# Gate logits of a mixture-of-experts layer by token tile between the tile products, and ranks by accumulated bf16 products

## The edit

The gate logits are made tile by tile, with the turned token tile as the weights and the 8 columns of gate_w moved, so that the tokens come out on the partitions, all in one bank. The turns and gate products of tiles 0 to 4 stand between the products of tiles 6 to 9. The second group of the normalisation is split into tiles 5 to 8 and tile 9. The copy of the logits to SBUF and the turning back are gone. The two 0/1 matrices are copied to bf16 by ScalarE; one product with the first and ten with the second, whose right side is one tile's choice repeated for all later tiles, accumulate the ranks in one bank. The experts' bases are made by additions shifted by 1, 2 and 4. The store of rows_d goes out in three groups instead of two.

```diff
+NORMS = (((0, 5), (5, 10)),
+         ((0, 5), (5, 9), (9, 10)),
...
         def turn_bank(which, i):
-            return (7, 2)[i % 2] if which == 0 else (7, 5)[i >= 6 and i % 2] if which == 3 else (6 if which == 1 else 0) + i % 2
+            return (7, 2)[i % 2] if which == 0 else (7, 5)[i >= 6 and i % 2] if which == 3 else (6 if i < 5 or i % 2 else 0) if which == 1 else i % 2
...
-            behind = 1 if which == 3 and i <= 6 else 2
+            behind = 1 if which == 3 and i <= 6 or which == 1 and i <= 5 else 2
...
-                    turned = 0
+                    def gate_logits(i):
+                        if i == 0:
+                            pe.wait_ge(s_gate_w, 32)
+                        pe.wait_ge(s_evac, NT + i + 1)
+                        for b in range(KB):
+                            ins = nc.tensor.matmul(bank[0:TP, 7, i * E0:(i + 1) * E0], xn_c[:, b, i * TP:(i + 1) * TP], gate_w[:, b],
+                                                   start=b == 0, stop=b == KB - 1)
+                        return ins
+
+                    def between(place):
+                        if place < HALF:
+                            norm_turn(pe, 1, place, rows1)
+                        if 0 < place <= HALF:
+                            gate_logits(place - 1)
                     for i in range(NT):
-                        if i >= HALF + 2:
-                            for _ in range(2):
-                                if turned < HALF:
-                                    norm_turn(pe, 1, turned, rows1)
-                                    turned += 1
                         if i >= 2:
                             pe.wait_ge(s_outc, i - 1)
+                            if i >= 7:
+                                between(2 * (i - 7) + 1)
                             tile_products(i, graph_parts)
                         pe.wait_ge(s_qz, KB * min(len(CHUNKS), i * TP // CHUNKS[0][1] + 1))
+                        if 6 <= i < NT - 1:
+                            between(2 * (i - 6))
                         tile_products(i, attention_part).then_inc(s_out, 1)
-                    pe.wait_ge(s_gate_w, 32)
                     pe.wait_ge(s_outc, NT - 1)
-                    for c, (a, w) in enumerate(CHUNKS):
-                        while turned * TP < a + w:
-                            norm_turn(pe, 1, turned, rows1)
-                            turned += 1
-                        pe.wait_ge(s_evac, NT + (a + w) // TP)
-                        for b in range(KB):
-                            ins = nc.tensor.matmul(bank[0:E0, c, 0:w], gate_w[:, b], xn_c[:, b, a:a + w],
-                                                   start=b == 0, stop=b == KB - 1)
-                        ins.then_inc(s_lgc, 1)
+                    norm_turn(pe, 1, 5, rows1)
+                    for i in range(6, NT - 1):
+                        norm_turn(pe, 1, i, rows1)
+                        gate_logits(i - 1)
+                    gate_logits(NT - 2)
+                    norm_turn(pe, 1, NT - 1, rows1)
+                    gate_logits(NT - 1).then_inc(s_lgc, 1)
...
                     def _(pe):
-                        for c, (a, w) in enumerate(CHUNKS):
-                            pe.wait_ge(s_lgs, c + 1)
-                            for i in range(a // TP, (a + w) // TP):
-                                ins = nc.tensor.transpose(bank[0:TP, 6, i * E0:(i + 1) * E0], logits_c[:, i * TP:(i + 1) * TP],
-                                                          ident[0:E0, 0:E0])
-                        ins.then_inc(s_lg, 1)
+                        pe.wait_ge(s_mask16, 2)
                         pe.wait_ge(s_oh, 2)
-                        hot = m01[:].rearrange("p t e -> p (t e)")
-                        nc.tensor.matmul(bank[0:TP, 1, 0:NT * E0], before[0:TP, 0:TP], hot, start=True, stop=True)
-                        nc.tensor.matmul(bank[0:TP, 2, 0:NT * E0], ones[0:TP, 0:TP], hot, start=True, stop=True).then_inc(s_pre, 1)
+                        nc.tensor.matmul(bank[0:TP, 1, 0:(NT + 1) * E0], before_16, m01[:].rearrange("p t e -> p (t e)"),
+                                         start=True, stop=False)
+                        for i in range(NT):
+                            later = m01[:, i].unsqueeze(1).to_broadcast([TP, NT - i, E0])
+                            ins = nc.tensor.matmul(bank[0:TP, 1, (i + 1) * E0:(NT + 1) * E0].rearrange("p (t e) -> p t e", e=E0),
+                                                   ones_16, later, start=False, stop=i == NT - 1)
+                        ins.then_inc(s_pre, 1)
...
-                        for c, (a, w) in enumerate(CHUNKS):
-                            dve.wait_ge(s_lgc, c + 1)
-                            nc.vector.tensor_copy(logits_c[:, a:a + w], bank[0:E0, c, 0:w]).then_inc(s_lgs, 1)
+                        V.memset(m01[:, NT], 0.0)
+                        V.memset(sums_e[:], 0.0)
+                        V.memset(tbl[:], 0.0)
                         dve.wait_ge(s_gate_w, 32)
-                        dve.wait_ge(s_lg, 1)
-                        lg = bank[0:TP, 6, 0:NT * E0].rearrange("p (t e) -> p t e", e=E0)
+                        dve.wait_ge(s_lgc, 1)
+                        lg = bank[0:TP, 7, 0:NT * E0].rearrange("p (t e) -> p t e", e=E0)
...
-                        chain(V.memset(tot[:, 0], 0.0))
                         dve.wait_ge(s_pre, 1)
-                        for i in range(NT):
-                            chain(V.tensor_tensor(tot[:, i + 1], tot[:, i], bank[0:TP, 2, i * E0:(i + 1) * E0], ALU.add))
-
+                        ranks = bank[0:TP, 1, 0:(NT + 1) * E0].rearrange("p (t e) -> p t e", e=E0)
...
-                        chain(V.memset(tbl[:, 1, 0:1], 0.0))
-                        chain(V.memset(tbl[:, 0, E0:E0 + 1], 0.0))
-                        for e in range(E0):
-                            chain(V.tensor_tensor(tbl[:, 1, e + 1:e + 2], tbl[:, 1, e:e + 1], tbl[:, 0, e:e + 1], ALU.add))
+                        chain(V.tensor_copy(sums_e[:, 0, 4:], tbl[:, 0, 0:E0]))
+                        for step in range(2):
+                            here = sums_e[:, step]
+                            chain(V.tensor_tensor(sums_e[:, step + 1, 4:], here[:, 4:], here[:, 4 - 2 ** step:4 + E0 - 2 ** step], ALU.add))
+                        chain(V.tensor_tensor(tbl[:, 1, 1:], sums_e[:, 2, 4:], sums_e[:, 2, 0:E0], ALU.add))
                         V.tensor_copy(table_i[:], tbl[0:1]).then_inc(s_table, 1)
-                        pre = bank[0:TP, 1, 0:NT * E0].rearrange("p (t e) -> p t e", e=E0)
-                        chain(V.tensor_tensor(rank[:], tot[:, 0:NT], pre, ALU.add))
-                        chain(V.scalar_tensor_tensor(rank[:], over_t(tbl[:, 1, 0:E0]), float(SLOT), rank[:], ALU.mult, ALU.add))
+                        chain(V.scalar_tensor_tensor(rank[:], over_t(tbl[:, 1, 0:E0]), float(SLOT), ranks[:, 0:NT], ALU.mult, ALU.add))
...
                     def _(act):
+                        nc.scalar.copy(before_16, before[0:TP, 0:TP]).then_inc(s_mask16, 1)
+                        nc.scalar.copy(ones_16, ones[0:TP, 0:TP]).then_inc(s_mask16, 1)
                         act.wait_ge(s_oh, 1)
                         act_n.add(nc.scalar.activation(pr[:], pr[:], ACT.Exp))
```

More of the change, by code:

```diff
@@ L52 @@
 HALF = NT // 2
-LAST_NORMS = ((0, 5), (5, 8), (8, 10))
+NORMS = (((0, 5), (5, 10)),
+         ((0, 5), (5, 9), (9, 10)),
+         ((0, 5), (5, 10)),
+         ((0, 5), (5, 8), (8, 10)))
+NORMS_BEFORE = (0, 2, 5, 7)
 SUMMED = ((0, 2), (2, 8), (8, 10))
@@ L162, in norm_tiles @@
         def norm_tiles(which, c):
-            return slice(*LAST_NORMS[c]) if which == 3 else slice(c * HALF, (c + 1) * HALF)
+            return slice(*NORMS[which][c])
         def norm_variance(c, which=0):
@@ L170, in norm_root @@
             tiles = norm_tiles(which, c)
-            act.wait_ge(s_var, 2 * which + c + 1)
+            act.wait_ge(s_var, NORMS_BEFORE[which] + c + 1)
             nc.scalar.activation(rs_root[:, tiles], rs_var[:, tiles], ACT.Sqrt).then_inc(s_sqrt, 1)
@@ L175, in norm_apply @@
             norm_rstd(dve, chain, which, c)
-            for i in range(c * HALF, (c + 1) * HALF):
+            for i in range(*NORMS[which][c]):
                 norm_row(dve, which, i, rows)
@@ L180, in norm_rstd @@
             tiles = norm_tiles(which, c)
-            dve.wait_ge(s_sqrt, 2 * which + c + 1)
+            dve.wait_ge(s_sqrt, NORMS_BEFORE[which] + c + 1)
             refine_rsqrt(chain, rstd[:, tiles], rs_var[:, tiles], rs_root[:, tiles], rs_tmp[:, tiles])
@@ L578, in _ @@
                         sp.dma_start(dst[:], t[name].partition_broadcast(TP)).then_inc(s_w0, 16)
-                    for c in range(2):
-                        sp.wait_ge(s_normed, NT + (c + 1) * HALF)
-                        tiles = slice(c * HALF, (c + 1) * HALF)
+                    for a, b in NORMS[1]:
+                        sp.wait_ge(s_normed, NT + b)
+                        tiles = slice(a, b)
```

(30 more changed lines are left out.)

## The computation

```python
xn = _layernorm(x, axis=-1)
x = x + _L0_gnn_ref(xn, edge_index, ...) + _L0_mix_ref(xn[None], ...)[0]
x = x + _L0_ffn_ref(_layernorm(x, axis=-1)[None], gate_w, gate_b, w1, b1, w2, b2)[0]

def _L0_ffn_ref(x, gate_w, gate_b, w1, b1, w2, b2):      # 1250 x 512, E = 8, H = 1024, TOP_K = 2
    scores = jax.nn.softmax(xf @ gate_w + gate_b, axis=-1)
    top_w, top_i = jax.lax.top_k(scores, TOP_K)
    top_w = top_w / top_w.sum(axis=-1, keepdims=True)
    combine = jnp.zeros((T, n_experts), xf.dtype).at[jnp.arange(T)[:, None], top_i].add(top_w)
    for e in range(n_experts):
        h = jax.nn.gelu(xf @ w1[e] + b1[e], approximate=False)
        out = out + combine[:, e:e + 1] * (h @ w2[e] + b2[e])
```

## Baseline

| what | before |
|---|---|
| median of 3 runs | 1207.78 us |
| profiled execution, its own time | 1210.23 us |
| its span | 1208.4 us |
| TensorE matmul busy | 1053.0 us (87%) |
| VectorE busy | 599.3 us (50%) |
| ScalarE busy | 269.4 us (22%) |
| last tile product ends, about | 402.3 us |
| block with the gate logits ends, routing block begins | about 421.0 us |
| ScalarE loads its table for Exp | at 421.03, for 1.28 us |
| first turn of a gathered slot | 455.04 us |

### One profiled run, no edit

The page is one execution under the profiler, slowest core; times in us unless marked ns, Lnnn a source line. Parts: engine busy times, 40 slices in busy tenths (PEclk is TensorE's granted clock), DMA queues, the critical chain, the costliest instruction groups (busy, mean ns, idle before and its releaser), DMA issues. The chain is left out here.

```text
span 1208.4 us, 16056 instructions
## 1 busy us (share of the span) xinstructions
PE 1053.0 (87%) x5393; PEld 758.0 (63%) x5393; DVE 599.3 (50%) x1557; ACT 269.4 (22%) x583; POOL 87.1 (7%) x126
## 2 busy tenths in 40 slices
PE   0899999999999809999999999619899989999948
PEld 0355558843444308999999999514577867666636
DVE  4997761035542355554555546293540033764564
ACT  0332221111000104332332333113101120422230
POOL 0000104000000001111111211100000000000000
PEclk9999999999999858999999999859999995999979
DMA  6000003000010144451424424382001000000012
GB/s 195 1 1 1 1 16 144 2 0 1 1 42 1 47 154 174 176 207 35 164 86 169 154 83 181 88 221 80 1 2 35 1 1 1 1 1 1 1 44 85
DMA packets 34977, 78.39 MB, mean 65 GB/s; under 512 B 4815, under 2 KB 5896, under 8 KB 34912
## 3 DMA queue, kind: packets, MB, share of 16 engines
q1 hardware_dynamic: 27921, 58.78, 14.4%
q0 software_dynamic: 4000, 13.11, 3.2%
q10 hardware_dynamic: 2991, 5.65, 1.8%
HBM read 66.11 MB, written 11.41 MB: 64 GB/s over the span
## 5 line engine op out<-in xcount | busy, mean ns | idle before, releaser
L1087 PEld LDWEIGHTS bank<-slot_c,w_sb 128*128 128x128 f32 x1536 | 177.9, 194 | 3.0 <-DVE slot_c L1133 1.2
L1087 PE MATMUL bank<-slot_c,w_sb 128*128 128x128 f32 x1536 | 178.3, 278 | 0.8 <-DVE slot_c L1133 0.8
L1117 ACT ACTIVATE hid<-bank,b_sb 128x128 f32<-128x128 f32 x192 | 70.4, 367 | 194.3 <-PE bank L1087 194.2
L1096 PE MATMUL bank<-w_hi,hid_hi 128*128 128x512 f32 x192 | 77.2, 402 | 0.0
L1096 PE MATMUL bank<-w_lo,hid_hi 128*128 128x512 f32 x192 | 75.1, 391 | 0.0
L1096 PE MATMUL bank<-w_hi,hid_lo 128*128 128x512 f32 x192 | 74.8, 390 | 0.0
L250 PE MATMUL bank<-w_kv,xn_c 128*125 128x512 f32 x160 | 73.0, 599 | 0.0
L1379 PE MATMUL bank<-xn_c,qi 128*128 128x250 f32 x320 | 69.4, 380 | 2.8 <-PEq L1284 2.8
L1144 DVE CAST hid_hi<-hid 128x128 fp32r<-128x128 f32 x192 | 46.0, 240 | 45.0 <-ACT hid L1117 43.1
L1379 PEld LDWEIGHTS bank<-xn_c,qi 128*128 128x128 f32 x320 | 61.6, 193 | 10.6 <-issue 3.2
L1152 DVE TENSOR_TENSOR y_sb<-bank,b_sb 128x512 f32<-128x512 f32 x24 | 16.6, 691 | 98.6 <-PE bank L1096 98.6
(11 more groups left out here) (316 smaller groups left out, 1722.3 us busy)
## 6 DMA issues: line engine op xcount, KB each, us to landing
w_sb<-in_L_ffn_w SPq DMA_DIRECT2D x16, 2048.0 KB
out_x<-x_res SPq DMA_DIRECT2D x10, 250.0 KB
x_res<-in_x ACTq DMA_DIRECT2D x2, 1120.0 KB
rows_d<-rows SPq DMA_DIRECT2D x2, 1120.0 KB
w_kv<-in_L_mix_w_qkv SPq DMA_DIRECT2D x1, 2048.0 KB, 8.0
b_sb<-in_L_ffn_b SPq DMA_DIRECT2D x8, 256.0 KB
qi<-in_L_mix_W_qkv SPq DMA_DIRECT2D x1, 2048.0 KB, 8.5
got<-rows_y SPq DMA_DIRECT2D x3, 448.0 KB
```

Source lines behind the costliest of these rows:

```text
L1087: ins = nc.tensor.matmul(hid_p[:, f % 4], w1_sb[:, q, b, f * P:(f + 1) * P], slot_c[:, b], start=b == 0, stop=b == KB - 1)
L1096: ins = nc.tensor.matmul(y_p, left[:, f], right[:, q, f], start=f == 0 and k == 0, stop=f == FB - 1 and k == 2)
L1117: nc.scalar.activation(hid[:, f], hid_p[:, f % 4], ACT.Gelu, bias=b1_sb[:, q, f:f + 1]).then_inc(s_gelu, 1)
```

## Timing with the edit

Change in run time: -0.81%.

The changed kernel takes 1198.23 us (median of 4 runs, 1197.0 to 1200.09) beside 1207.84 us for the kernel before in the same comparison: a ratio of 0.9919, 95% interval 0.9902 to 0.9936. Forecast were 1200.0 us.

The account below looks back on a forecast made before the run. TensorE was taken to bound the kernel up to the last tile product, then a serial chain to the experts. Terms +5.1 - 10.6 - 2.2 - 1.0 - 0.2 = -8.9 gave 1198.9, plus one given back: 1200.0 us, range 1196.5 to 1204.0.

Parts of the forecast that it names:

- five gate products between tile products: Gate products of tiles 0 to 4, about 1.0 us each, stand where TensorE has no slack: +5.1 us.
- 10.6 us less from the last tile product to Exp: From last tile product to first routing operation: 10.4 us instead of 21.0, tiles 5 to 8 overlapping VectorE's tile 9.
- The microsecond that the forecast gave back for a lower clock: Added to the summed 1198.9 us for a lower clock during the small products, making 1200.0 us.
- The table load behind two copies: Before the routing, the Exp table load behind two new ScalarE copies costs some 1.0 us more.
- 2.2 us less by bf16 products: In the routing, ten additions (1.93 us) go and the bf16 products should end slightly sooner: -2.2 us.
- The bases and the rank addition: In the routing, eight base additions and two memsets become four short operations, -1.0 us; one rank addition, -0.2 us.
- The way to slower that the prediction feared: Nearly empty gate products lower the clock inside the tile products: 12 us more, 1212 us; chance of slower 0.04.

## Looking back

### Why the prediction was right, and which of its terms were off

**The main cause.** The forecast was 1200.0 us; measured were 1198.23, beside 1207.84 before. The kernel gains because TensorE's turns and gate products of tiles 5 to 8, and ScalarE's copies of them, now run while VectorE is still at work on tile 9. Between VectorE's first addition for tile 9 and the first operation of the routing there are 10.24 us instead of 20.60; about 2.2 of these 10.4 are the copy of the logits and their turning back, which are gone. It takes two things together: tiles 5 to 8 must be normalised ahead of tile 9, and every queue must have its work in an order that lets tile 9 pass. With the split of the normalisation alone, in the kernel before, the time was 1207.87 us (ratio 1.0012, interval 0.9990 to 1.0034): VectorE waited 6.8 us for tile 9's root, and TensorE, after 2.3 us without work, did the rest at half the clock (0.50). With the split undone in the changed kernel it was 1209.1 us (1.0021, 0.9984 to 1.0057). With the split and TensorE's turns moved ahead of the old chunks of gate products it was 1202.34 us (0.9950, 0.9919 to 0.9982), in a kernel that has neither the new layout nor the new ranks. Its stretch from tile 4 to the experts (from VectorE's first addition for tile 4 to TensorE's turn of the first gathered slot) is 5.9 us shorter than before (100.09 against 106.00).

**The layout by tile is not what pays.** With the split and the ranks as before, the new layout takes 100.30 us over that stretch; the old layout with the split and the turns first takes 100.09, though its turn of tile 9 still waits 3.1 us. The layout spares the copy and the turning back (about 2.2 us) and leaves a shorter tail, and pays 4.4 us for five gate products between tile products. In this change it also keeps tile 9's root from waiting: only two gate products of one tile each stand ahead of the turn of tile 8, and the root runs 0.3 us after its variance is ready (6.6 us with the split alone). The old layout with the new ranks and the split was not run.

**The forecast that five gate products between tile products cost 5.1 us: right in kind, 0.7 us too high.** TensorE had no slack there, as forecast. The term measured 4.4 us: from tile 4 to tile 9 VectorE's additions lie 58.02 us apart instead of 53.65, and come back to 53.65 when these products are moved to the end. One costs 0.87 us, not the 1.0 put in. The Trainium skill, "TensorE: Matmul & The Clock Gate", section "LDWEIGHTS (loading the stationary operand)", says that the time of a weight load follows its number of columns. The trace agrees in direction: a gate product's eight instructions with 125-column loads took 0.94 us for only 8 columns moved, and in the kernel before a load of 8 columns took 0.09 us where one of 125 took 0.19.

**The forecast of 10.6 us less from the last tile product to Exp: right in kind, a microsecond too much.** Measured are 9.6 us (VectorE's first addition for tile 9 to Exp: 21.42 us before, 11.86 after). The forecast counted from 402.30, the end of a window that lies 0.4 us ahead of that addition. Counted from the addition, the row of tile 9 was forecast after 5.9 us and stood after 6.1. The term that was mis-sized is the tail behind it: the last turn took 1.09 us and the last gate product 1.85, both at half the clock (0.52 in the last 5.5 us), where 0.5 and 1.0 had been put in. The microsecond that the forecast gave back for a lower clock about covers this. The table load behind two copies cost 0.8 us where 1.0 was put in: Exp started 1.6 us after the routing's first operation, 0.8 before.

**The forecast of 2.2 us less by bf16 products: 0.4 us too much.** Exp to the first use of the totals fell by 1.8 us (7.60 to 5.84). The ten additions went, but eleven bf16 products did not end sooner than four fp32 instructions: ten of them took 1.21 us where all four fp32 ones took 1.1, in both kernels at half the clock (0.50). The bases and the rank addition gave 1.27 us, with 1.2 forecast. With the ranks put back as before the stretch was 2.4 us longer, not 3.0, mostly because Exp then no longer waits behind two copies (1.2 us behind the routing's first operation instead of 1.6). The times of that kernel spread too far (1200 to 1214 us) to say so by themselves.

**The way to slower that the prediction feared did not come.** It was that the small products pull the clock down inside the tile products, as eight gate instructions of 500 columns had taken 4.91 us instead of 3.5 behind the pause of the kernel before. The 3.5 are these, ahead of that pause:

```profile
402.58 3.52 PE L710 MATMUL bank<-xn_c,gate_w 128*8 128x500 f32 x8
```

Between tile products the nearly empty products left the granted clock at 1.00 through 39 us. It fell where they stood by themselves: with the five gate products put at the end of the block, TensorE was busy for all of 10 us at a mean grant of 0.51, a gate product took about 1.7 us, and the kernel took 1201.25 us, where 1196 had been forecast for it. The Trainium skill has a rule on this, "TensorE: Matmul & The Clock Gate", section "What's actually happening": the clock is gated by how busy the engine has been. By that rule the pause before the turns in the kernel before lowers the clock, and the trace agrees (0.50 behind 2.4 us without work); but a TensorE that the profile shows as fully busy was held at half the clock too, and there the measurement decides.

**The rest of the 9.6 us.** The stretch from tile 4 to the experts gives 8.1 us, in two traces of the changed kernel (97.88 and 97.93 us against 106.00). The forecast sum for it was 7.9 after the give-back. That these two lie so close is in part luck: the cost was put 0.7 us too high and the savings 1.4 us too high. The other 1.5 us of the measured gain were not in the forecast. About 1 us of them lies in the first expert slot: the turn of the second slot follows that of the first after 10.95 and 10.87 us in the two traces of the changed kernel and after 11.95 before, and the granted clock of the first 15 us of the experts is 0.81 in both and 0.74 before. Why the clock comes back sooner there no run shows; in five other kernels, with the same code there, the turn comes after 11.4 to 11.9 us. What lies behind that slot differs between executions of one kernel: from the first expert slot to the first product with we_hi in the last block the first trace of the changed kernel took 712.8 us and its second 715.6, the trace of before 717.9, and the five others 713.7 to 714.7. Measured once more, the changed kernel took 1200.31 us beside 1209.2, a gain of 8.9 us.

### What to carry to other kernels

- Splitting a group of work so that its first part can overlap may give nothing: follow it through the order of every queue that it touches. Here the root for the last tile stood behind a copy for the tile before it, the copy waited for a turn, and the turn stood behind two chunks of products; VectorE waited 6.8 us. Putting the turns ahead of the chunks shortened that kernel's stretch by 6.4 us (106.51 to 100.09).
- Look at the granted clock before you move small products to the end. Between products of 512 columns a gate product cost 0.87 us here; in a tail of turns and gate products alone it cost 1.7 to 1.85 us once the clock had fallen.
- When a change does several things, run the pieces alone and together: here the split alone gave no gain (1207.87 us) and the rest without it none either (1209.1 us), and together they gave 1198.2 us.

### What the runs showed of the hardware beyond expectation

- TensorE at 100% busy can be granted half the clock: 10 us of 8-column products and one turn ran at 0.51, while 16 instructions of 500 columns in about the same place, of the kernel with the split and the turns first, ran at 1.00. The window of their last 2.8 us:

```profile
409.00:411.80 2.80, 2.80 (x8) 0.45 (x6) 0.00 (x0) 0.00 (x0) 0.00 (x0) 1.00 0.30 91
```

- Bf16 weight loads of 125 columns came every 0.12 us, those of 128 columns every 0.05 us, both at the clock of 0.50 (timeline of the kernel after):

```profile
425.01 1.19 PEld L895 LDWEIGHTS bank<-chosen,ones 125*125 125x125 bf16 x10
...
433.68 0.52 PEld L901 LDWEIGHTS bank<-hot_id,hot_spot 125*128 125x128 bf16 x10 [7.47 <-issue]
```

The Trainium skill, "TensorE: Matmul & The Clock Gate", section "Weight-path perf modes — Fast Weight Load (FWL) and DoubleRow", says that the fast weight load is on for 128 weights of a type other than FP32; these two rows agree with it. The DMA was busy (0.97) in the first and idle in the second, the products beside them moved 8 to 80 columns in the first and 58 in the second, and a padding to 128 columns was not tried, so the cause is not shown.
